# A gated cross-attention block: which engine's DMA queue copies K's high words and which one loads the soft queries

### What does this kernel compute?

```python
qk = einsum('bhqd,bhkd->bhqk', Q, K)              # Q, K, V = linear(layernorm(x)), linear(ctx), linear(ctx)
scores = qk / sqrt(dk)
feats = stack([scores.mean((-2, -1)), scores.max(-1).mean(-1), softmax(scores).var(-1, ddof=1).mean(-1)])
hidden = gelu(linear(gelu(linear(feats, w1, b1)), w2, b2))
t = exp(clip(linear(hidden, w3, b3), LOG_T_MIN, LOG_T_MAX))
out = softmax(qk / (2 * t)) @ V
x = x + tanh(g_xattn) * linear(out, Wo, bo)
x = x + tanh(g_ffn) * bit_linear(silu(conv1d(bit_linear(layernorm(x), w1))), w2)
```

### What was edited?

In passes 1 to 7 ScalarE issues the two copies of each unit's high words, placed among its activations; SyncE keeps the copy of the low words (and, for batch 0, all three). SyncE issues the three loads of the soft queries and the load of the maxima, behind the first four units of a pass, and for the last batch between the load of x and the last two loads of the first feed-forward weights.

```diff
--- before.py
+++ after.py
@@ -330,8 +330,9 @@
                 g, n = K_UNITS[u]
                 s = (4 * b + g) % 2
                 sp.wait_ge(k_hi_done, KU * b + u + 1)
-                for r in (0, 2):
-                    sp.dma_start(f32(k4[r::4, k_slot(b, g), :, halves[n]]), f32(kh[:, s, halves[n]])).then_inc(k4_in[s], 16)
+                if b == 0:
+                    for r in (0, 2):
+                        sp.dma_start(f32(k4[r::4, k_slot(b, g), :, halves[n]]), f32(kh[:, s, halves[n]])).then_inc(k4_in[s], 16)
                 sp.wait_ge(k_lo_done, KU * b + u + 1)
                 sp.dma_start(f32(k4[1::4, k_slot(b, g), :, halves[n]]), f32(kl[:, s, halves[n]])).then_inc(k4_in[s], 16)
 
@@ -339,6 +340,18 @@
 
                 for r, part in ((0, 0), (1, 0), (2, 1)):
                     sp.dma_start(f32(q4[r::4]), q_parts[b, part]).then_inc(q_in, 16)
+
+            def load_soft_q(i):
+
+                if i:
+                    sp.wait_ge(st_ready, NST * i)
+                else:
+                    sp.wait_ge(rows_set, 2)
+                sp.wait_ge(qs_done, i + 1)
+                for r, part in ((0, 0), (1, 0), (2, 1)):
+                    sp.dma_start(f32(qs4[r::4]), f32(q_soft_hl[:, part])).then_inc(qs_in, 16)
+                sp.wait_ge(max_rows_done, i + 1)
+                sp.dma_start(f32(qs4[3:4]), f32(max_rows[:])).then_inc(qs_in, 16)
 
             sp.wait_ge(rows_set, 1)
             for u in range(KU):
@@ -370,6 +383,7 @@
                     sp.wait_ge(rows_set, 2)
                 for u in range(4):
                     stack_keys(b, u)
+                load_soft_q(i)
                 sp.wait_ge(st_ready, NST * i + KT)
                 stack_keys(b, 4)
                 stack_keys(b, 5)
@@ -393,6 +407,7 @@
             load_w1(1)
             sp.wait_ge(st_ready, NST * (B - 1))
             sp.dma_start(x1[:], x.rearrange("b s d -> s b d")).then_inc(x2_in, 16)
+            load_soft_q(B - 1)
             sp.wait_ge(v_ready, KT * B)
             load_w1(2)
             load_w1(3)
@@ -978,6 +993,21 @@
                 nc.scalar.activation(kh[:, s % 2, halves[n]], bank(k_bank(b, u), c1=w), ACT.Identity, bias=bk_c[:, g : g + 1],
                                      accum_out=k_sum[:, b % 2, g, n : n + 1]).then_inc(k_hi_done, 1)
 
+            def stack_high(b, u):
+
+                g, n = K_UNITS[u]
+                s = (4 * b + g) % 2
+                i = b - 1
+                if u >= 4:
+                    act.wait_ge(st_ready, NST * i + (KT if u < 6 else 2 * KT))
+                elif i:
+                    act.wait_ge(st_ready, NST * i)
+                else:
+                    act.wait_ge(rows_set, 2)
+                act.wait_ge(k_hi_done, KU * b + u + 1)
+                for r in (0, 2):
+                    act.dma_start(f32(k4[r::4, k_slot(b, g), :, halves[n]]), f32(kh[:, s, halves[n]])).then_inc(k4_in[s], 16)
+
             def value_copy(b, kt):
 
                 act.wait_ge(v_ready, KT * b + kt + 1)
@@ -993,18 +1023,6 @@
             def inverse_t(i):
                 act.wait_ge(log_t_done, i + 1)
                 nc.scalar.activation(inv_t[:], log_t[:], ACT.Exp, scale=-1.0).then_inc(inv_t_done, 1)
-
-            def load_soft_q(i):
-
-                if i:
-                    act.wait_ge(st_ready, NST * i)
-                else:
-                    act.wait_ge(rows_set, 2)
-                act.wait_ge(qs_done, i + 1)
-                for r, part in ((0, 0), (1, 0), (2, 1)):
-                    act.dma_start(f32(qs4[r::4]), f32(q_soft_hl[:, part])).then_inc(qs_in, 16)
-                act.wait_ge(max_rows_done, i + 1)
-                act.dma_start(f32(qs4[3:4]), f32(max_rows[:])).then_inc(qs_in, 16)
 
             def exp1(b, h):
                 act.wait_ge(max_done, H * b + h + 1)
@@ -1073,14 +1091,17 @@
             for b in range(1, B):
                 i = b - 1
                 key_high(b, 0)
+                stack_high(b, 0)
                 key_high(b, 1)
+                stack_high(b, 1)
                 gelu(i, 0)
                 key_high(b, 2)
+                stack_high(b, 2)
                 gelu(i, 1)
                 key_high(b, 3)
+                stack_high(b, 3)
                 inverse_t(i)
                 value_copy(b, 0)
-                load_soft_q(i)
                 value_copy(b, 1)
                 exp1(b, 0)
                 value_copy(b, 2)
@@ -1091,17 +1112,21 @@
                 key_high(b, 4)
                 pair(i, 1)
                 pair(i, 2)
+                stack_high(b, 4)
                 exp1(b, 4)
                 exp1(b, 5)
                 key_high(b, 5)
+                stack_high(b, 5)
                 pair(i, 3)
                 exp1(b, 6)
                 key_high(b, 6)
                 pair(i, 4)
                 pair(i, 5)
+                stack_high(b, 6)
                 exp1(b, 7)
                 exp1(b, 8)
                 key_high(b, 7)
+                stack_high(b, 7)
                 pair(i, 6)
                 exp1(b, 9)
                 value_copy(b, 3)
```

### What did one profiled run look like?

How to read it: one execution, slowest core, us unless ns; L and a number is a source line. 1 busy time by engine, 2 the same in 40 slices (tenths; PEclk the granted TensorE clock), 3 DMA queues, 4 the chain that set the end, 5 groups by cost and what they waited for, 6 DMA issues and landing times.

```text
span 768.1 us, 13090 instructions
## 1 busy us (share of the span) xinstructions
PE 637.8 (83%) x4902; PEld 533.2 (69%) x4902; DVE 516.8 (67%) x1074; ACT 404.7 (53%) x718; POOL 350.9 (46%) x341
## 2 busy tenths in 40 slices
PE   0766946999899899889899989989964877987786
PEld 0766825888788788779779868878852656876642
DVE  6953369587387577667838747757754766388987
ACT  0234564566366456556536636645652568598700
POOL 9500125068148437616905823852575557233300
PEclk9978965999999999999999999999976885898899
DMA  9377961631621622343162161152536004000002
GB/s 249 128 254 195 263 205 56 203 117 34 225 78 41 209 97 70 113 146 118 33 226 96 51 228 61 59 167 99 198 80 204 28 1 137 1 1 0 1 19 67
DMA packets 51169, 87.57 MB, mean 114 GB/s; under 512 B 14942, under 2 KB 42718, under 8 KB 49058
## 3 DMA queue, kind: packets, MB, share of 16 engines
q1 hardware_dynamic: 43076, 73.02, 29.4%
q10 hardware_dynamic: 8030, 13.72, 5.6%
HBM read 41.35 MB, written 4.92 MB: 60 GB/s over the span
## 4 chain that ended last, share of the span: by engine, by line
PE 56%; DVE 17%; ACT 10%; DMA 6%; issue 4%; POOL 3%; SPq 1%; ACTq 1%; POOLq 0%; DVEq 0%
PE psum L568 33%; PE psum L669 8%; PE psum L654 6%; PE psum L686 5%; DMA w_seen<-in_f_w 3%; DMA k<-kl 3%; DVE neg_max L1279 2%; DVE g_act L1565 2%; PE psum L901 2%; POOL e_sum L448 2%; DVE e_stats L1285 1%; DVE g_q L1566 1%; ACT w_seen L965 1%; ACT e L1013 1%; ACT g_size L1237 1%
## 5 line engine op out<-in xcount | busy, mean ns | idle before, releaser
L448 POOL TENSOR_TENSOR e_sum<-e_sum,e 128x400 f32<-128x400 f32 (+1 forms) x128 | 134.3, 1049 | 64.9 <-ACT e L1025 58.7
L1279 DVE TENSOR_REDUCE neg_max<-psum 100x1 f32<-100x722 f32 x128 | 114.3, 893 | 69.3 <-PE psum L654 69.3
L1013 ACT ACTIVATE e<-psum,neg_max 100x722 f32<-100x722 f32 x128 | 110.2, 863 | 80.2 <-DVE neg_max L1279 79.5
L1285 DVE BATCH_NORM_STATS2 e_stats<-e 100x6 f32<-100x361 f32 x256 | 123.4, 525 | 8.9 <-ACT e L1013 8.8
L568 PE MATMUL psum<-ctx_lo,wk_hi 128*128 128x360 f32 (+1 forms) x256 | 90.9, 355 | 24.4 <-POOL ctx_lo L425 24.4
L448 POOL TENSOR_TENSOR e_sum<-e 128x400 f32<-128x400 f32 x32 | 34.0, 1062 | 162.5 <-ACT e L1025 147.0
L669 PEld LDWEIGHTS psum<-qs,k 128*128 128x128 f32 (+1 forms) x768 | 95.9, 190 | 12.6 <-ACT e L1025 11.5
L669 PE MATMUL psum<-qs,k 128*128 128x100 f32 (+1 forms) x768 | 95.0, 268 | 7.9 <-ACT e L1025 7.8
L654 PE MATMUL psum<-k,q 128*100 128x362 f32 (+1 forms) x256 | 74.1, 378 | 25.5 <-ACT e L1013 21.1
L1025 ACT ACTIVATE e<-psum 128x400 f32<-128x400 f32 x192 | 86.2, 502 | 13.3 <-PE psum L669 11.8
L568 PE MATMUL psum<-ctx_hi,wk_hi 128*128 128x360 f32 (+1 forms) x256 | 88.0, 344 | 0.0
(11 more groups left out here) (177 smaller groups left out, 1216.9 us busy)
## 6 DMA issues: line engine op xcount, KB each, us to landing
k<-kh SPq DMA_DIRECT2D x64, 181.0 KB, 3.1
ctx_raw<-in_ctx_t SPq DMA_DIRECT2D x8, 1444.0 KB, 7.6
k<-kh SPq DMA_DIRECT2D x64, 180.0 KB, 3.5
w_seen<-in_f_w ACTq DMA_DIRECT2D x16, 512.0 KB, 4.5
k<-kl SPq DMA_DIRECT2D x32, 181.0 KB, 4.3
k<-kl SPq DMA_DIRECT2D x32, 180.0 KB, 4.0
q<-q_parts SPq DMA_DIRECT2D x24, 200.0 KB, 3.1
qs<-q_soft_hl ACTq DMA_DIRECT2D x24, 200.0 KB, 2.3
```

The source lines that it names most:

```text
L448: pool.tensor_tensor(acc, e2[0:n, (v - 1) % NE, :] if kt == 1 else acc, e2[0:n, v % NE, :], ALU.add).then_inc(e2_added, 1)
L1013: nc.scalar.activation(e1[:, h % 2, :], scores_of(h % 2), ACT.Exp, bias=neg_max[:, stat_col(h) : stat_col(h) + 1]).then_inc(e1_ready, 1)
L1279: dve.tensor_reduce(neg_max[:, s : s + 1], scores_of(h % 2), AX.X, ALU.max, negate=True).then_inc(max_done, 1)
L1285: last = dve.bn_stats(e_stats[:, h, n, :], e1[:, h % 2, HALF * n : HALF * (n + 1)])
```

### What were the times without the change?

| | before |
|---|---|
| median of 3 runs | 768.5 us (767.6 to 769.92) |
| profiled execution, its own time | 771.21 us |
| its span | 768.1 us |
| granted TensorE clock, mean | 0.915 |
| PE busy | 637.8 us (83%) |
| DVE busy | 516.8 us (67%) |
| ACT busy | 404.7 us (53%) |
| POOL busy | 350.9 us (46%) |
| queue of SyncE, share of the 16 DMA engines | 29.4% |
| queue of ScalarE, the same | 5.6% |

### What was predicted before the run?

The prediction took TensorE to set the time inside the passes. It summed +5.2 (table load) + 2 (exponentials) - 3.7 (K's landings) - 0.5 (last stage) = +3.0 us, giving 771.5 us, range 766 to 778.

### Did it help?

The kernel now needs 1.2% more time.

| | before | after |
|---|---|---|
| median | 768.21 us (767.6 to 769.92, 4 runs) | 779.52 us (773.4 to 783.16, 4 runs) |
| ratio, 95% interval | | 1.0116 [1.0062, 1.0171] |
| profiled execution, its own time | 771.21 us | 773.4 us |
| its span | 768.1 us | 771.6 us |

A forecast was written before the change was run, and what follows sets the result against it.

The forecast's parts named there:

- direction: Whole kernel: slower by over 0.3% had chance 0.54, within 0.3% 0.29, faster by over 0.3% 0.17.
- The late table load: Behind each pass's fourth unit: two issues push the temperature's table load 1.25 us; TensorE waits about 0.75 us, +5.2 us.
- The earlier landings of K: In the passes: K's words land sooner, so TensorE's waits for them probably all come back, at most 3.7 us.
- The pairs among the exponentials: Behind units 4 to 7 of a pass: issue pairs push exponentials, +0.3 us a pass, +2 us.
- The last stage: In the last stage: ScalarE gives up four issues that end ahead of ln_sd, -0.5 us.
- The feed-forward weights: In the last stage: SyncE loads them behind the soft queries, about 28 us later, expected just in time.
- The other side: Strongest opposite case: soft table load hidden, only K's 3.7 us and the last stage count, about 765 us; no chance given.

The follow-up runs named there:

- the high words alone: Kernel before with only the copies of K's high words given to ScalarE, which keeps the soft-query and maxima loads: 781.94 us against 769.31 us, ratio 1.012.

### Why was the prediction right in direction and too small in size?

**The outcome and its main cause.** The change made the kernel slower: 779.52 us against 768.21 us (ratio 1.0116 [1.0062, 1.0171]), and 777.18 us against 769.31 us when it was run again (1.0094 [1.0063, 1.0126]). The cause is one pair of DMA issues in ScalarE's order. In each of seven passes ScalarE now issues the two copies of the fourth unit's high words ahead of the exponential of the temperature and of that exponential's table load. With the pair put behind the exponential, and all else of the change kept, the kernel took 770.44 us, as before (ratio 0.999 [0.9956, 1.0025]). With this pair alone given to ScalarE in the kernel before it took 777.34 us against 770.85 us (1.0085 [1.0049, 1.012]). So it is enough, and nearly all of the loss goes with it. Moving more gave nothing more: with the pairs of the second and third units put behind the two gelus as well (three pairs moved), the kernel took 771.72 us against 770.85 us (1.0023 [0.9994, 1.0052]).

**The late table load (predicted: TensorE waits 0.75 us in each of 7 passes, +5.2 us).** Right in place and nearly in size. In the fifth pass of the changed kernel the table load starts 1.62 us behind the accumulator read, where it had started 0.02 us behind it, and TensorE waits 0.98 us for max_2t. The chain of work that ended last runs through these links in pass 1 of the changed kernel (start us, us, what; ACTq are the two issues, L1025 is the table load and the exponential):

```profile
142.28 0.54 ACTq L1009
...
142.85 0.63 ACTq L1009
...
143.50 1.28 ACT L1025
...
144.80 0.22 ACT inv_t L1025
```

In the trace the waits for max_2t sum to 0.7 us in pass 1 and 4.3 us in passes 2 to 7, 5.0 us in all. In the runs the pair is worth more: 6.7 us when it is moved behind the exponential (8.0 us by the ratios), and 6.5 us when it alone is given to ScalarE, with an interval of 3.8 to 9.3 us that also holds the forecast 5.2. What the 1.5 us or more beyond the waits are was not isolated and stays open. The granted clock doesn't settle it: its median over the runs was 0.914 with the change against 0.918 before, but 0.916 against 0.915 with the pair alone. The Trainium skill, "ScalarE: Activation LUTs", section "What ACT_TABLE_LOAD costs", gives about 1283 ns for a table load; the trace agrees with 1.28 us. The same section adds a drain of about 1380 ns for each switch of the set; before the change the load began 0.02 us behind the instruction ahead of it (390.95 us) and the exponential 0.01 us behind the load, so for this switch the trace does not agree.

**The earlier landings of K (predicted: -3.7 us).** The mechanism is right: high words land 2.6 us after issue instead of 3.1, low words 3.6 instead of 4.3, and no trace with all high words in ScalarE's queue has a wait of TensorE for them. The size is one execution's wait, and the largest seen: with only the loads of the soft queries moved to SyncE and K's copies as before, it was 1.7 us. What the landings gave back in time is not shown. With the temperature's pair moved, all that is left of the change together came to 1.1 us over before by the medians (770.44 to 769.31) and to 0.8 us under it by the ratio, whose interval (0.9956 to 1.0025) is -3.4 to +1.9 us. In the single traces of passes 2 to 7 that kernel waits 3.7 us less for K and 1.4 us more for GpSimd's sums, and the stretch is 3.1 us shorter (376.78 to 373.67), 1.2 us of it TensorE's busy time (356.42 to 355.19); but it begins 3.0 us later (145.33 instead of 142.33), with the gelu's wait ahead of it. The Trainium skill, "DMA: Bandwidth & Descriptors", section "Issuing engines are not separate DMA queues", says that a second issuing engine saves only the sequencer's time for issuing. The traces agree in that the bytes are the same (87.57 and 87.58 MB) and some 0.6 us per issue moved to the other engine. But the time from a copy's own issue to its landing fell too, by 0.5 to 0.9 us, and what did that was not isolated.

**The pairs among the exponentials (predicted: 0.3 us a pass, +2 us).** Right in kind, and nearer to 1.3 us in the traces. The exponentials of the first softmax do not come later for TensorE: its wait for them is 3.7 us in five passes before and after. Where a pair stands behind exponentials, its first issue begins beside the last of them and does not hold it up (411.75 and 411.80 us).

```profile
411.75 0.55 ACTq L1009 DMA_DIRECT2D k<-kh  x1
411.80 0.49 ACT L1043 ACTIVATE e<-psum 82x400 f32<-82x400 f32 x1
```

But the exponentials of the second softmax that stand behind a pair do wait. ScalarE's waits from 190 to 508 us have this line with the change, and none like it before:

```profile
ACT e L1043 <- issue: 3.4, 2, 2.0
```

GpSimd adds up these exponentials, and TensorE waits for the sums. Its waits in passes 2 to 7, first before, then with the change:

```profile
PE psum L695 <- POOL e_sum L448: 5.0, 6, 0.9
PE psum L710 <- POOL e_sum L463: 6.3, 6, 1.4
```

This wait was 5.9 to 6.4 us in every trace with all pairs on ScalarE, and 5.0 us again with only the soft queries moved. That the late exponentials make it longer is inferred from this; what it costs in time was not measured, as no run took these pairs alone away.

**What the sum left out.** In pass 1 the pairs behind the first two units hold up the gelu of the features. In later passes the features themselves come late (TensorE waits up to 1.2 us for heads_out ahead of them), so a table load 1.3 us later is mostly still in time (one wait of 1.6 us, in the execution with the high words alone); pass 1 has no such wait. There TensorE stood for the gelu 1.3 us with the change (2.0 us in its second trace), 2.4 us with the temperature's pair moved, and 1.1 us with three pairs moved. The row of the changed kernel:

```profile
139.04 0.29 PE L645 MATMUL psum<-hid,tw_s 128*64 128x16 f32 x2 [1.33 <-ACT hid L1020]
```

**The last stage (predicted: -0.5 us).** Right. Between the last transpose of max_2t and the standard deviations the chain is 0.56 us shorter (8.44 to 7.88 us); it is 7.88 us in all five traces in which SyncE issues these four loads, and 8.40 to 8.44 us in the three in which ScalarE does. The feed-forward weights issued at 600.03 us instead of 567.97 held nothing up, and with the soft queries alone moved the kernel took 768.81 us against 769.31 us (ratio 0.9993 [0.9955, 1.003]: no cost, and a gain too small to see).

**The size.** Forecast +3.0 us; measured +7.9 us (777.18 to 769.31), and +11.3 us between the medians of the first four runs each. The first median, 779.5 us, lies above the range's upper end of 778; its ratio times the time before gives 777.1 us. That the sum was too small is shown: the interval of the repeated runs is 4.8 to 9.7 us. How the miss of 4.9 us splits is not. By the medians the pair ahead of the temperature cost 6.7 us, not 5.2, and all other parts together 1.1 us, where -2.2 us were forecast (+2 - 3.7 - 0.5); by the ratios it is 8.0 and -0.8 us, and -2.2 lies within the interval of the latter. All measures of the pair (6.5, 6.7 and 8.0 us) lie above the 5.2 that the sum took from a wait of 0.75 us a pass, though their intervals don't exclude it. The gelu of pass 1, 1.1 to 2.4 us of waiting, was left out.

**The other side (predicted: 765 us if the table load is hidden).** With the table load in fact out of the way, the kernel took 770.44 us, not 765; its trace has the waits for the gelu in pass 1 (2.4 us) and for the sums (1.4 us more), which that case put at nothing.

### What carries over to other kernels?

A DMA issue is an instruction in its engine's order: before moving copies to a busy engine's queue, look for the short activation or table load that stands behind each place, and put the issues behind it. A wait seen in one trace is not yet a time: the wait for K's words was 3.7 us in one execution and 1.7 us in another with the same copies, and the pair of issues cost 6.5 to 6.7 us where the trace shows 5.0 us of waits for it. So look at a wait in more than one execution before it goes into a sum. A move that shortens a queue is worth testing in halves, since here one half cost nothing that could be measured and the other held the loss.

### What did the runs show of the hardware that was not expected?

A pair of DMA issues ahead of an instruction and the same pair behind it differ in kind. Ahead of the temperature's table load it delayed it by 1.3 to 1.8 us in the two traces of the change; with the pair put behind the exponential, its first issue (392.84 us) began 0.23 us before the end of the table load (391.79 us, 1.28 us long). And a pair of issues isn't always 1.2 us: the first of pass 1 took 1.48 us in the changed kernel and 2.61 us with three pairs moved, and there the next unit's high words began 2.80 us after the activation ahead of them.
